# A reordered software pipeline for the self attention of a decoder layer

**Trace summary.** The page is one execution under the profiler, slowest core; times in us unless marked ns, Lnnn a source line. Parts: engine busy times, 40 slices in busy tenths (PEclk is TensorE's granted clock), DMA queues, the critical chain, the costliest instruction groups (busy, mean ns, idle before and its releaser), DMA issues.

```text
span 763.2 us, 25650 instructions
## 1 busy us (share of the span) xinstructions
PE 668.9 (88%) x10344; PEld 570.9 (75%) x10344; DVE 546.0 (72%) x1405; ACT 418.3 (55%) x965; POOL 308.6 (40%) x310
## 2 busy tenths in 40 slices
PE   3788888887589999999999989598598999999983
PEld 2677777775578999999999978587475777777862
DVE  5677877776668888888888888676358444487795
ACT  1556666565256666666666654355454555556651
POOL 1433433443432333333222222767302743771782
PEclk9989999999599999999999999799799999999997
DMA  8900000000300000000000000111511244231222
GB/s 262 270 3 4 2 4 3 3 3 9 103 23 23 23 24 24 22 24 9 10 9 9 10 3 8 42 40 37 146 39 39 83 124 120 82 107 49 60 70 70
DMA packets 52018, 38.10 MB, mean 50 GB/s; under 512 B 3904, under 2 KB 48448, under 8 KB 51904
## 3 DMA queue, kind: packets, MB, share of 16 engines
q1 hardware_dynamic: 47808, 28.07, 12.6%
q0 software_dynamic: 4096, 8.40, 3.8%
HBM read 19.94 MB, written 16.52 MB: 48 GB/s over the span
## 4 chain that ended last, share of the span: by engine, by line
PE 50%; DVE 11%; POOL 5%; issue 3%; ACT 2%; DMA 1%; POOLq 0%; DVEq 0%; ACTq 0%
PE banks L981 5%; POOL x_sorted L524 4%; PE banks L830 4%; PE banks L876 4%; PE banks L855 4%; PE banks L832 4%; PE banks L831 4%; PE banks L865 3%; PE banks L983 3%; PE banks L982 3%; DVE ff_hidden L1192 2%; PE banks L1002 2%; PE banks L842 2%; PE banks L1003 2%; PE banks L992 2%
## 5 line engine op out<-in xcount | busy, mean ns | idle before, releaser
L1432 POOL TENSOR_TENSOR ca_prob<-ca_prob,ca_rsum 128x1024 f32<-128x1024 f32 x32 | 60.9, 1906 | 179.7 <-DVE ca_rsum L1095 179.6
L303 POOL TENSOR_TENSOR sa_prob<-sa_logit,sa_top 128x512 f32<-128x512 f32 x64 | 65.4, 1043 | 102.9 <-DVE sa_top L252 102.9
L1192 DVE TENSOR_TENSOR ff_hidden<-ff_gated,banks 128x256 f32<-128x256 f32 x110 | 46.1, 419 | 60.9 <-ACT ff_gated L1381 60.2
L1456 POOL DMA_INDIRECT ff_back<-y_sorted,rt_pos x64 | 61.8, 966 | 53.7 <-DMA y_sorted<-ff_rows 35.3
L830 PE MATMUL banks<-ca_t_hi,ca_wqk 128*128 128x256 f32 x256 | 78.5, 307 | 4.8 <-DVE ca_t_lo L1070 2.0
L524 POOL DMA_INDIRECT x_sorted<-act,rt_pos x64 | 61.9, 968 | 45.9 <-DVE rt_pos L508 27.2
L831 PE MATMUL banks<-ca_t_hi,ca_wqk 128*128 128x256 f32 x256 | 74.2, 290 | 0.0
L832 PE MATMUL banks<-ca_t_lo,ca_wqk 128*128 128x256 f32 x256 | 74.2, 290 | 0.0
L1381 ACT ACTIVATE ff_gated<-banks 128x256 f32<-128x256 f32 x110 | 42.3, 385 | 55.1 <-PE banks L983 54.2
L327 ACT ACTIVATE sa_prob<-sa_prob 128x512 f32<-128x512 f32 x64 | 40.4, 631 | 36.1 <-POOL sa_prob L303 35.2
L981 PE MATMUL banks<-w_hi,ca_t_hi 128*128 (+1 forms) x110 | 54.3, 493 | 6.2 <-DVE ff_hidden L1192 1.9
(11 more groups left out here) (200 smaller groups left out, 1983.4 us busy)
## 6 DMA issues: line engine op xcount, KB each, us to landing
ff_rows<-x_sorted SPq DMA_DIRECT2D x8, 512.0 KB, 6.2
y_sorted<-ff_rows SPq DMA_DIRECT2D x8, 512.0 KB, 4.8
x_sorted<-zeros SPq DMA_DIRECT2D x1, 2752.0 KB, 12.8
x_sorted<-zeros SPq DMA_DIRECT2D x1, 2240.0 KB, 20.8
ca_cn<-in_ctx SPq DMA_DIRECT2D x16, 128.0 KB, 2.2
ca_w_raw<-in_L_ffn_We SPq DMA_DIRECT2D x16, 128.0 KB, 2.5
out<-ff_total SPq DMA_DIRECT2D x7, 256.0 KB
w<-in_L_ffn_We SPq DMA_DIRECT2D x2, 512.0 KB, 5.2
```

Source lines behind the costliest of these rows:

```text
L303: nc.gpsimd.tensor_tensor(heads(prob[:, i % 2, part]), heads(logit[:, i % 2, part]), over_keys(top[:, i % 2, hs]), ALU.subtract).then_inc( ...
L1192: nc.vector.tensor_tensor(hidden[:, n % 2, :], gated[:, n % 2, :], ps_u[n % 2][:, FF:2 * FF], ALU.mult).then_inc(f["mul"], 1)
L1432: nc.gpsimd.tensor_tensor(heads(prob[:, p, :]), heads(prob[:, p, :]), over_keys(rsum[:, p, :]), ALU.mult).then_inc(s["norm"], 1)
L1456: nc.gpsimd.indirect_dma_start(back[half][:, kth, t, :], None, h["y"], bass.IndirectOffsetOnAxis(h["pos"][:, kth, t:t + 1], 0)).then_inc(h ...
```

**Starting point.**

- time, median of 3: 764.47 us
- the profiled execution's own time: 764.96 us
- its span in the profile: 763.2 us
- busy over the span: TensorE, VectorE, ScalarE, GpSimd: 88%, 72%, 55%, 40%
- scores, first and last instruction: 14.3 to 175.9 us
- idle time of TensorE before the scores until `sa_pt` (L364), all steps: 17.1 us, 30 times

**Computes.**

```python
qkv = x @ Wqkv                                  # 16 heads of 8
logits = einsum('bihd,bjhd->bhij', q, k) / sqrt(8)
logits = logits + SLOPES * (pos[None, :] - pos[:, None])
logits = where(causal, logits, -inf)
attn = softmax(logits)
x = layernorm(x + einsum('bhij,bjhd->bihd', attn, v).reshape(...) @ Wout)
```

**Change tried.** TensorE's order in a step becomes: scores, output projection (of pair i-4 in place of i-3), products with v, keys, transposes of the probabilities, queries, transpose of x, transpose of the output, values. VectorE takes the maximum ahead of masking k, and adds the output of pair i-4. ScalarE copies the transposed probabilities right behind the exponentials, ahead of queries, x, output and values. The output projection moves from bank 6 to bank 4, the values from bank 7 to bank 6, and queries are alone in bank 7. The semaphore of queries and values is split in two. One step is added at the end of TensorE's loop.

```diff
-    turned_x, turned_out, added = (ps[:, 6, P * n:P * n + P] for n in range(3))
-    queries, values_out, keys = ps[:, 7, 0:P], ps[:, 7, P:2 * P], ps[:, 2, 0:P]
+    turned_x, turned_out, values_out = (ps[:, 6, P * n:P * n + P] for n in range(3))
+    queries, keys, added = ps[:, 7, 0:P], ps[:, 2, 0:P], ps[:, 4, P:2 * P]
...
+            def project_out(i):
...
+                pe.wait_ge(s["ot"], i + 1)
+                pe.wait_ge(s["o"], min(i + 2, PAIRS))
+                if i >= 1:
+                    pe.wait_ge(s["y"], i)
...
-            for i in range(-2, LAST):
+            for i in range(-2, LAST + 1):
                 if exists(i):
                     scores(i)
+                if exists(i - 4):
+                    project_out(i - 4)
                 if exists(i - 2):
                     attend(i - 2)
                 if exists(i + 1):
-                    values(i + 1)
+                    project_keys(i + 1)
+                if exists(i - 1):
+                    turn_prob(i - 1)
+                if exists(i + 1):
                     project_queries(i + 1)
                 if exists(i + 2):
                     turn_x(i + 2)
                 if exists(i - 3):
                     turn_out(i - 3)
                 if exists(i + 1):
-                    project_keys(i + 1)
-                if exists(i - 1):
-                    turn_prob(i - 1)
-                if exists(i - 3):
-                    project_out(i - 3)
+                    values(i + 1)
...
             for i in range(-2, LAST + 1):
-                if exists(i - 4):
-                    statistics(i - 4)
                 if exists(i):
                     add_bias(i)
+                    largest(i)
                 if exists(i + 1):
                     mask_keys(i + 1)
-                if exists(i):
-                    largest(i)
                 if exists(i - 2):
                     normalise(i - 2)
-                if exists(i - 3):
-                    add_out(i - 3)
+                if exists(i - 4):
+                    add_out(i - 4)
+                    statistics(i - 4)
...
             def x_in_turned(i):
                 actv.wait_ge(s["xt_ps"], i + 1)
+                if i >= 1:
+                    actv.wait_ge(s["v_ps"], i)
...
                 if exists(i - 1):
                     exps(i - 1)
+                    prob_in(i - 1)
                 if exists(i + 1):
-                    values_in(i + 1)
                     queries_in(i + 1)
                 if exists(i + 2):
                     x_in_turned(i + 2)
                 if exists(i - 3):
                     out_in(i - 3)
-                if exists(i - 1):
-                    prob_in(i - 1)
+                if exists(i + 1):
+                    values_in(i + 1)
```

More of the change, by code:

```diff
@@ L116, in self_attention @@
     s = {n: sem("sa_" + n) for n in (
-        "xt_ps", "xt", "qv", "k_ps", "qt", "km", "v", "score", "logit", "top", "shift", "prob", "pt_ps", "pt", "av", "rsum", "o",
+        "xt_ps", "xt", "q_ps", "k_ps", "v_ps", "qt", "km", "v", "score", "logit", "top", "shift", "prob", "pt_ps", "pt", "av", "rsum", "o",
         "ot_ps", "ot", "y_ps", "y", "st", "causal", "ones")}
     LAST = PAIRS + 3
-    turned_x, turned_out, added = (ps[:, 6, P * n:P * n + P] for n in range(3))
-    queries, values_out, keys = ps[:, 7, 0:P], ps[:, 7, P:2 * P], ps[:, 2, 0:P]
+    turned_x, turned_out, values_out = (ps[:, 6, P * n:P * n + P] for n in range(3))
+    queries, keys, added = ps[:, 7, 0:P], ps[:, 2, 0:P], ps[:, 4, P:2 * P]
     summed = ps[:, 4:6, 0:8 * (HD + 1)].rearrange("p c (j d) -> p c j d", d=HD + 1)
@@ L148, in scores @@
                 ins.then_inc(s["score"], 1)
+            def project_out(i):
+                if i == 0:
+                    pe.wait_ge(wout_in, 32)
+                pe.wait_ge(s["ot"], i + 1)
+                pe.wait_ge(s["o"], min(i + 2, PAIRS))
+                if i >= 1:
+                    pe.wait_ge(s["y"], i)
+                nc.tensor.matmul(added, ot[:, :], wout[:, :], start=True, stop=True).then_inc(s["y_ps"], 1)
             def attend(i):
@@ L154, in attend @@
                     pe.wait_ge(s["o"], i)
+                if i >= 3:
+                    pe.wait_ge(s["y"], i - 2)
                 for j in range(8):
@@ L160, in attend, with project_keys @@
                 ins.then_inc(s["av"], 1)
-            def values(i):
+            def project_keys(i):
                 if i == 0:
@@ L166, in values, with project_queries @@
                 if i >= 1:
[L167 to L179, removed]
                     pe.wait_ge(s["logit"], i)
                 nc.tensor.matmul(keys, wqkv[:, D:2 * D], xt[:, i % 2, :], start=True, stop=True).then_inc(s["k_ps"], 1)
+            def project_queries(i):
+                if i >= 1:
+                    pe.wait_ge(s["qt"], i)
+                nc.tensor.matmul(queries, wqkv[:, 0:D], xt[:, i % 2, :], start=True, stop=True).then_inc(s["q_ps"], 1)
             def turn_x(i):
@@ L189, in turn_x @@
                     pe.wait_ge(x_rest, 16)
+                if i >= 2:
+                    pe.wait_ge(s["v"], i - 1)
                 if i >= 6:
-                    pe.wait_ge(s["y"], i - 5)
+                    pe.wait_ge(s["ot"], i - 5)
                 nc.tensor.transpose(turned_x, act[:, i, :], ident[:, :]).then_inc(s["xt_ps"], 1)
@@ L195, in turn_out, with values @@
                 pe.wait_ge(s["o"], i + 1)
+                pe.wait_ge(s["v"], min(i + 4, PAIRS))
                 if i >= 1:
-                    pe.wait_ge(s["y"], i)
+                    pe.wait_ge(s["ot"], i)
                 nc.tensor.transpose(turned_out, o[:, :], ident[:, :]).then_inc(s["ot_ps"], 1)
+            def values(i):
+                w = wqkv[:, 2 * D:3 * D].rearrange("p (j h d) -> p j h d", h=2, d=HD)
+                if i >= 1:
+                    pe.wait_ge(s["v"], i)
+                for b in range(2):
+                    for side in range(2):
+                        ins = nc.tensor.matmul(values_out[T * side:T * side + T, T * b:T * b + T], xt[:, i % 2, T * b:T * b + T],
+                                               w[:, :, side ^ b, :], start=True, stop=True)
+                ins.then_inc(s["v_ps"], 1)
             def turn_prob(i):
@@ L327, in exps @@
                     nc.scalar.activation(prob[:, i % 2, part], prob[:, i % 2, part], ACT.Exp).then_inc(s["prob"], 1)
[L329 to L337, removed]
             def queries_in(i):
+                actv.wait_ge(s["q_ps"], i + 1)
                 if i >= 2:
@@ L342, in queries_in, with x_in_turned @@
                 nc.scalar.activation(qt[:, i % 2, :], queries, ACT.Copy, scale=SA_SCALE).then_inc(s["qt"], 1)
+            def x_in_turned(i):
+                actv.wait_ge(s["xt_ps"], i + 1)
+                if i >= 1:
+                    actv.wait_ge(s["v_ps"], i)
+                if i >= 5:
+                    actv.wait_ge(s["ot_ps"], i - 4)
+                nc.scalar.activation(xt[:, i % 2, :], turned_x, ACT.Copy).then_inc(s["xt"], 1)
             def values_in(i):
-                actv.wait_ge(s["qv"], i + 1)
+                actv.wait_ge(s["v_ps"], i + 1)
                 if i == 0:
@@ L354, in out_in @@
                 actv.wait_ge(s["ot_ps"], i + 1)
+                actv.wait_ge(s["v_ps"], min(i + 5, PAIRS))
                 if i >= 1:
```

**Outcome.** Run time went down by 2.6%.

The changed kernel takes 744.3 us (median of 4 runs, 743.95 to 745.0) against 764.21 us before (median of 4): ratio 0.9737, 95% interval 0.9716 to 0.9759, 19.9 us faster. The profiled executions' spans are 743.3 and 763.2 us.

The account below looks back on a forecast made before the run. TensorE plus one hand-over, ScalarE's copy of the transposed probabilities, bounds a self-attention step. About 30 steps at 0.5 us give 15 us, the clock 2 us: 764.5 - 17 = 747.5 us; predicted 748 us, 739 to 757 in 8 of 10 cases.

Parts of the forecast that it names:

- The scores wait for the copy of the transposed probabilities, and hiding it gains about half a microsecond a step.: Self attention, TensorE before the scores: idle 0.56 us a step awaiting ScalarE's copy; hiding it saves 0.45 to 0.5 us.
- VectorE's idle time before km goes, as the maximum fills it.: Self attention, VectorE before masking k: its idle 1.0 us a step largely goes, filled by the maximum.
- Some tenths of the gap stay, as the queries are copied after the probabilities.: Self attention, before the scores: they need queries that ScalarE copies after the probabilities, so some tenths of the gap may stay.
- The forecast step of 4.3 us: Self attention after the change: full-clock steps of about 4.3 us, near 4.06 us of it TensorE work.
- The 4.75 us: Self attention before the change: full-clock step length, from 104 TensorE instructions a step and 438 in 20 us.
- The full clock is granted more often, for 2 us.: Self attention, TensorE without the gap: full clock more often, up to 0.3 us a step more off, counted as 2 us.
- The gain reaches the end.: Behind the self attention: nothing waits for another thing that runs as long, so the whole 17 us arrives, giving 747.5 us.
- Slower, 776 us, if half of the steps ran at the low clock.: Self attention, denser order: half the steps near 6 us, average 5.5 us, costing 12 us; chance of slower 0.06.

**Why the prediction was right, and where a step of it was off.**

The main cause is that each step of the self attention lost two waits of TensorE, one ahead of the scores on ScalarE's copy of the transposed probabilities and one ahead of the products with v on VectorE's normalised output, and became 0.50 us shorter: 4.91 to 4.41 us at full clock, 31 times, 15.5 of the 19.9 us. The runs part it in two. The full-clock step was 4.91 us before, 4.68 us with VectorE's order alone changed (755.9 us), 4.67 us with everything but VectorE's order changed (751.75 us), and 4.41 us with both (744.3 us). Each half gives about a quarter of a microsecond, with or without the other. Within the half that is not VectorE's, TensorE's order, ScalarE's order and the moved banks were not changed one by one in the kernel before, so how they share it is not shown.

- "The scores wait for the copy of the transposed probabilities, and hiding it gains about half a microsecond a step." The total held: 0.50 us, where 0.45 to 0.5 was forecast. Put back by one swap on ScalarE, queries ahead of the probabilities, the gap became 0.84 us and the kernel took 769.6 us; put back by a useless copy ahead of the queries, 0.60 us, it took 764.8 us. So this hand-over can undo the whole gain. But the step of the argument that laid all of the gain on this one gap failed: about half came from VectorE's order. And what hides the copy is the work behind the transposes on TensorE: the copy starts 0.63 us after them before and 0.64 us in the changed kernel, so that in the kernel before it was not late for being ScalarE's last.
- "VectorE's idle time before km goes, as the maximum fills it." It went, but the forecast gave it no price, because VectorE is no bottleneck by its busy time (3.9 us of a step of 4.9). The trace of the kernel before held the price: TensorE stood idle for 0.16 us ahead of the products with v until VectorE had normalised the previous pair. These products started 0.84 us after the scores, and 0.62 us after them with VectorE's order alone changed. Here an engine that waited early in its own order and worked late made the next engine wait, though it was busy for 80% of the time.
- "Some tenths of the gap stay, as the queries are copied after the probabilities." They did in the weight loads, 0.22 us a step on the queries (0.77 us before). The forecast step of 4.3 us, 4.06 us of TensorE's work and some tenths of gap, was 0.11 us too short: over two steps TensorE is busy for 4.31 us of each 4.41. The step before was 4.91 us and not 4.75 us, so that the two lengths were off by 0.11 and 0.16 us in the same direction and the difference held; that is in part luck. The 4.75 us came from dividing the instructions of a window of 20 us by those of a step. Such a window holds no whole number of steps; the distance of two starts in the timeline is the length of a step.
- "The full clock is granted more often, for 2 us." The direction was right and the term was too small, and that covers the 3 us between the forecast of 747.5 us and the measured 744.3 us: in the last 26 steps the low clock had cost 5.8 us, and the changed kernel lost nothing there. Keeping TensorE busy with two useless products in the old gap, at an unchanged step of 4.91 us, made the kernel 6.1 us faster (759.3 against 765.4 us), which is the price of the clock by itself.
- "The gain reaches the end." 20.6 us were ahead when the next stage began, 19.9 us at the end.
- "Slower, 776 us, if half of the steps ran at the low clock." It did not come, and its price does not add up: half of the steps at 6 us and half at the forecast 4.3 us average 5.15 us, about the 5.20 us that a step took before (161.2 us for 31).

Why the clock comes back is only partly settled. Filling the larger gap brought it back, with 0.16 us left ahead of the scores; so did, from 60 to 160 us, removing the smaller one, with the larger left at 0.61 us. The sum of the idle time does not order the runs either. Of the six windows of 20 us from 40 to 160 us, one was low with a gap of 0.84 us in a step of 5.15 us (the queries copied first) and one with 0.61 us in 4.68 us (VectorE's order alone changed); two were low with 0.60 us in 4.92 us (a useless copy in the changed kernel), and five in the kernel before, with 0.61 and 0.16 us in 4.91 us. What of the two short gaps before, in that order and rhythm, lowered it stays open.

**What to carry to other kernels.**

In a software pipeline, look at what each engine does between the end of its own wait and the next engine's need. Work that is ready (here the maximum) belongs into the wait, ahead of what is waited for, so that what comes behind it and hands something over (here the normalisation) is not late; a copy that another engine needs soon (here that of the transposed probabilities) belongs ahead of copies that come early enough anyway. Place the product whose result takes longest to be copied in the middle of the step, with small independent products behind it, and put the copy first in the other engine's order: the same program with one swap in that order lost the whole gain. Price a short idle time of TensorE also by the granted clock that the windows show.

**What the runs showed of the hardware.**

In the kernel before, the granted clock fell to its lower level, 1.2 GHz, in one step of every four to six, for more than half of the step. In one such step it is 0.50 from 105.6 to 108.8 us and 1.00 in the 5 us before 105 us; the eight transposes of the probabilities took longer, and the step was 6.03 us:

```profile
106.14 1.91 PE L208 MATMUL banks<-ident,sa_prob 128*128 128x128 f32 x8
...
108.83 0.69 PE L146 MATMUL banks<-sa_km,sa_qt 32*64 32x256 f32 x16 [0.35 <-ACT sa_pt L364]
```

They took 1.04 us at full clock. The window around them, and the one ahead:

```profile
100.00:105.00 5.00, 4.24 (x112) 3.56 (x108) 4.04 (x9) 3.24 (x9) 2.04 (x2) 1.00 0.02 3
105.00:110.00 5.00, 4.65 (x74) 3.93 (x73) 3.33 (x9) 3.10 (x9) 2.04 (x2) 0.66 0.00 0
```

Ahead of the fall TensorE had stood idle as in the steps around it, 0.61 us before the scores and 0.16 us before the products with v. The Trainium skill, "TensorE: Matmul & The Clock Gate", section "A second HAM failure mode: psum-queue depth-cycling", describes a kernel whose clock goes back and forth because TensorE idles shortly and often between groups of products. The kernel before agrees with that (six low steps in the last 26, 5.8 us), and so does the run with the gap filled (no long step after the fifth, and 6.1 us faster); the run with VectorE's order alone changed does not, as it kept a gap of 0.61 us in every step at a clock of 1.00 from 60 to 160 us. So short idle times are a chance to gain the clock back here, and no rule by their length came out of these runs.
